# Loading ScalarE's activation tables by hand, with one set for exponential and logarithm

## The diff under test

The helper `fetch_table` and its dummy activations are gone. At the same places a table load is written by hand, which turns off the automatic ones. Where the exponential's set was loaded, a set that holds both exponential and logarithm is loaded. Nothing is loaded ahead of the logarithm, nor behind it.

```diff
+EXP_SET, GELU_SET, GELU_TANH_SET = "natural_log_exp_and_others", "gelu_and_others", "gelu_apprx_tanh_and_others"
...
-            fetched = [0]
-
-            def fetch_table(func):
-
-                fetched[0] += 1
-                act.activation(scratch[:, fetched[0]:fetched[0] + 1], scratch[:, 0:1], func)
-
...
                     act.activation(ekq[:, k, :], ps[k][:, 0:S], ACT.Exp, bias=minus_one[:, 0:1]).then_inc(sem("ekq_sb"), 1)
-                fetch_table(ACT.Gelu_apprx_tanh)
+                act.preload_act_table_set(GELU_TANH_SET)
...
                 act.activation(act1[:, :], ps[3][:, 0:D], ACT.Gelu_apprx_tanh).then_inc(sem("act_sb"), 1)
-                fetch_table(ACT.Exp)
+                act.preload_act_table_set(EXP_SET)
                 fetch_fold(n, 2)
 
             act.wait_ge(sem("scratch_made"), 2)
-            fetch_table(ACT.Exp)
+            act.preload_act_table_set(EXP_SET)
...
             act.activation(g_ln[:, :], g_exp[:, :], ACT.Ln, bias=1.0).then_inc(sem("g_ln_sb"), 1)
-            fetch_table(ACT.Exp)
...
-                fetch_table(ACT.Gelu)
+                act.preload_act_table_set(GELU_SET)
...
                 if l < LAYERS - 1:
-                    fetch_table(ACT.Exp)
+                    act.preload_act_table_set(EXP_SET)
                     act.wait_ge(sem("f3_ps"), l + 1)
```

## The computation

```python
def reference(x, ctx_1024, ...):          # x, ctx: (8, 128, 128)
    x = x + _L0_attn_ref(_layernorm(x), ...)      # 8 blocks: linear attention with elu, then a GELU MLP
    x = x + _L0_xattn_ref(_layernorm(x), ctx, ctx, ...)   # mLSTM cell with input and forget gates
    x = x + _L0_ffn_ref(_layernorm(x), ...)       # 6 layers: windowed attention, gated GELU MLP
    return x

# in each of the 8 blocks
    gelu = lambda t: jax.nn.gelu(t, approximate=True)
    fmap = lambda t: jax.nn.elu(t) + 1.0
    Q = fmap(x @ Wq[i] + bq[i]);  K = fmap(x @ Wk[i] + bk[i])
    ...
    attn_out = gelu(V @ Wo[i] + bo[i])
    x = _ln(attn_out + residual, ln1_s[i], ln1_b[i])
    h = gelu(x @ W1[i] + b1[i])
    ff_out = gelu(h @ W2[i] + b2[i])
    x = _ln(ff_out + residual, ln2_s[i], ln2_b[i])

# in the gates
    log_fg = jax.nn.log_sigmoid(fg)
    cs = jnp.cumsum(log_fg, axis=2)
    ...
    D = jnp.exp(log_D - max_log_D)
    normalizer = jnp.maximum(jnp.abs(jnp.sum(C, axis=-1, keepdims=True)), jnp.exp(-max_log_D))

# in each of the 6 layers
    attn = jax.nn.softmax(sim, -1)
    ...
    return a * jax.nn.gelu(gate, approximate=False) @ W2 + b2
```

## Where the time went without the edit

| what | before |
|---|---|
| time, median of 3 runs (us) | 313.24 (312.78 to 313.75) |
| time of the profiled execution (us) | 313.72 |
| its span, slowest core (us) | 311.9 (cores 310.2 to 311.9) |
| PE busy | 266.1 us, 85% |
| ACT (ScalarE) busy | 183.7 us, 59%, 478 instructions |
| DVE (VectorE) busy | 174.9 us, 56% |
| POOL (GpSimd) busy | 97.5 us, 31% |
| table loads at L521 | 29, 37.2 us in all, 1283 ns each |
| dummy activations at L521 | 29, 203 ns each |
| a further table load ahead of the logarithm, L566 | 1.28 us |
| a copy of 64x128 elements that nothing overlaps, L645 | 0.27 us |
| wait of ScalarE for VectorE behind the reload of the exponential (ahead of L569) | 2.10 us |
| L521 in the chain that ended last | 2% of the span |

### Its profile

How to read it: one execution, slowest core, us unless ns; L and a number is a source line. 1 busy time by engine, 2 the same in 40 slices (tenths; PEclk the granted TensorE clock), 3 DMA queues, 4 the chain that set the end, 5 groups by cost and what they waited for, 6 DMA issues and landing times.

```text
span 311.9 us, 4723 instructions; the slowest of 8 cores (310.2 to 311.9 us)
## 1 busy us (share of the span) xinstructions
PE 266.1 (85%) x1664; PEld 170.6 (55%) x1664; DVE 174.9 (56%) x514; ACT 183.7 (59%) x478; POOL 97.5 (31%) x149
## 2 busy tenths in 40 slices
PE   2998887988889887798889799979997998899886
PEld 1565454655556644344754475457456644754574
DVE  2434535335354324597459736972786388549743
ACT  1353533656657534159656955794678558756862
POOL 1010120101201010296019503930491069008800
PEclk9999999999999979999999999999999999999999
DMA  6999970030343000000013003200400050000000
GB/s 124 312 330 268 332 267 5 0 116 27 128 143 128 3 0 0 0 3 0 1 59 149 0 2 120 85 0 3 188 19 0 0 205 2 1 2 0 1 2 8
DMA packets 4633, 23.65 MB, mean 76 GB/s; under 512 B 897, under 2 KB 1793, under 8 KB 3073
## 3 DMA queue, kind: packets, MB, share of 16 engines
q1 hardware_dynamic: 4610, 23.36, 22.5%
HBM read 23.29 MB, written 0.07 MB: 75 GB/s over the span
## 4 chain that ended last, share of the span: by engine, by line
PE 36%; POOL 19%; DVE 18%; ACT 16%; issue 8%; DMA 1%; SPq 0%; POOLq 0%; DVEq 0%; ACTq 0%
PE ps L239 6%; PE ps L442 6%; POOL inv L943 6%; POOL wf L964 5%; PE ps L298 3%; ACT cc L610 3%; ACT dd L610 3%; POOL ln_r L912 2%; ACT L521 2%; PE ps L303 2%; PE ps L406 2%; POOL wf L968 2%; PE ps L233 2%; POOL inv L953 2%; PE ps L247 2%
## 5 line engine op out<-in xcount | busy, mean ns | idle before, releaser
L239 PE MATMUL ps<-ident_h 128*128 128x512 bf16 x247 | 68.1, 392 | 2.9 <-ACT cc L610 2.1
L912 POOL TENSOR_TENSOR ln_r<-mv,minus_half 128x1 f32<-128x1 f32 x25 | 13.6, 542 | 157.0 <-DVE mv L671 157.0
L943 POOL TENSOR_TENSOR inv<-ss,minus_half 128x4 f32<-128x4 f32 x42 | 42.1, 1019 | 1.0
L521 ACT ACT_TABLE_LOAD x29 | 37.2, 1283 | 1.2 <-PEq L1063 0.7
L239 PEld LDWEIGHTS ps<-ident_h 128*128 128x128 bf16 x247 | 22.1, 101 | 24.2 <-ACT cc L610 3.5
L442 PE MATMUL ps<-pt,w 128*128 128x128 f32 x192 | 25.1, 279 | 0.0
L397 PE MATMUL ps<-wvo,xs 128*128 128x512 f32 x48 | 23.6, 593 | 0.0
L442 PEld LDWEIGHTS ps<-pt,w 128*128 128x128 f32 x192 | 23.2, 191 | 0.2
L825 DVE TENSOR_TENSOR wf<-ps,tabs 128x512 f32<-128x512 f32 x36 | 23.0, 681 | 0.0
L387 PE MATMUL ps<-w,xs 128*128 128x512 f32 x36 | 19.6, 627 | 2.0 <-DVE wf L814 2.0
L706 DVE TENSOR_TENSOR yy<-act,ps 128x128 f32<-128x128 f32 x16 | 4.6, 288 | 28.9 <-ACT act L547 21.2
(11 more groups left out here) (185 smaller groups left out, 545.5 us busy)
## 6 DMA issues: line engine op xcount, KB each, us to landing
w<-in_w_dram SPq DMA_DIRECT2D x6, 1557.0 KB, 8.9
wf<-in_wf_dram SPq DMA_DIRECT2D x6, 1024.0 KB, 6.0
w<-in_w_dram SPq DMA_DIRECT2D x7, 768.0 KB, 14.6
w<-in_w_dram SPq DMA_DIRECT2D x1, 576.0 KB, 6.5
qks<-in_qk_scale_dram SPq DMA_DIRECT2D x1, 384.0 KB, 21.5
cst<-in_consts_dram SPq DMA_DIRECT2D x1, 320.0 KB, 7.3
w<-in_w_dram SPq DMA_DIRECT2D x1, 192.0 KB, 4.1
tok<-in_x_dram SPq DMA_DIRECT2D x1, 64.0 KB, 1.9
```

What stands on the lines that cost most here:

```text
L239: pe.matmul(ps[bank][:, :].rearrange("p (h t) -> p h t", h=4), ident_h[:, :], ident_h[:, :].unsqueeze(1).to_broadcast([128, 4, 128]), star ...
L521: act.activation(scratch[:, fetched[0]:fetched[0] + 1], scratch[:, 0:1], func)
L912: pool.tensor_tensor(ln_r[:, :], mv[:, 1:2], minus_half[:, :], ALU.pow).then_inc(sem("ln_rstd"), 1)
L943: pool.tensor_tensor(inv3[t][:, h], ss3[t][:, h], minus_half[:, :].to_broadcast([128, 4]), ALU.pow)\
```

## A guess before measuring

The prediction took the kernel as one dependent chain through all engines. Layers' ends 0.8, end of block 7 0.1 and gates 0.4 summed to 1.3 us, so 311.9 us, range 311.3 to 312.9.

## Timing with the edit

The kernel now needs 0.61% less time.

| | before | after |
|---|---|---|
| time, median of all six executions (us) | 313.54 (312.78 to 328.51) | 311.72 (311.41 to 311.95) |
| median without the one at 328.51 us | 313.34 (312.78 to 314.06) | 311.72 |
| ratio, 95% interval | | 0.9939 (0.9925 to 0.9953) |
| profiled execution's time and span (us) | 313.72, 311.9 | 311.74, 309.9 |
| PE busy (us) | 266.1 | 265.0 |

The change makes the kernel faster: 1.6 us by the medians 313.34 and 311.72, and 1.9 us, with an interval of 1.5 to 2.4 us, by the ratio. 31 instructions are gone from ScalarE: 29 dummies and two table loads.

What follows compares the result with a forecast made beforehand.

Steps and rivals of the forecast that it cites:

- three terms of the sum: The predicted gains: 0.8 us at five layers' ends, 0.1 us at block 7's last weight copies, 0.4 us in the gates.
- Blocks: In the eight blocks: nothing gained, as after load and dummy ScalarE still waits 1.57 us for TensorE.
- Gates: Before the matmul on lf: four fillers cap the gain at 0.4 us; 0.9 us of the 1.28 us load go nowhere.
- the reload of the exponential: Behind the logarithm: it lies in a 2.1 us wait for VectorE, so removing it gives nothing.
- Five layers' ends: Without the dummy xs is shorter, near 0.27 us; the queries' matmuls start about 0.16 us earlier, 0.8 us over five layers.
- End of block 7: The same dummy stands ahead of the last weight copies of block 7; removing it gains 0.1 us.
- The other side: At layers' ends: joint set's load exceeds 1.28 us; at 1.9 us, five times 0.6 us give 314.9 us; slower: chance 0.05.

## Review

### Why the prediction was right, and where it was not

The forecast was 311.9 us, a gain of 1.3 us, in a range of 311.3 to 312.9 us. Measured were 311.72 us, a gain of 1.6 us by the medians (313.34 before) and of 1.5 to 2.4 us by the ratio's interval. The time lies in the range and the direction was right, but of the three terms of the sum two had the wrong size, in opposite directions (0.4 for 0.94 us, 0.8 for 0.47 us). That the total came out near is in part luck.

**The main cause** is the table load removed ahead of the logarithm in the gates. Below, the gates' time is taken on ScalarE from the start of its first instruction there (g_abs) to the start of the large exponential behind the logarithm (dd). With the joint set alone, and 28 of the 29 dummies kept, it was 4.60 instead of 5.54 us, and the kernel took 311.88 us (ratio 0.9955). With the dummies alone removed and that load kept, the gates stayed at 5.54 us and the traces gave 0.44 us elsewhere; the kernel took 312.43 us (ratio 0.9972). With the loads by hand and nothing else, it took 313.23 us, the same as before (ratio 1.0012).

**Blocks: nothing gained, as ScalarE still waits for TensorE behind load and dummy.** Right: 90.06 us before and 90.05 after; the wait grew from 1.57 to 1.78 us.

**Gates: 0.4 us, capped by the filler matmuls. The mechanism held, the size did not: it was 0.94 us.** lf is what VectorE makes of the logarithm, and TensorE's matmul on it (L347) stands behind four filler matmuls. The step that failed took TensorE's idle time between these fillers and that matmul, 0.42 us, for the gain. That number came from the slowest core, whose granted clock was 0.80 on average from 108 to 116 us; it reached its fillers 0.81 us after g_abs had started, a core at full clock 0.55 us after. On such a core the idle time was 0.67 us. On top of it the matmul starts before the modelled end of the filler ahead of it (116.22 against 115.36 + 1.03 = 116.39), 0.17 us, and its weight load now runs under the fillers (0.28 instead of 0.39 us), 0.11 us: 0.67 + 0.17 + 0.11 = 0.95. So the prediction also left out of its term what the matmul gains when TensorE has not stood idle ahead of it. That the fillers hold back the rest was right: with one filler instead of four the gates' time fell further to 4.26 us, so that load and fillers together gave 5.54 - 4.26 = 1.28 us, one load, and the kernel took 311.12 us. That the reload of the exponential costs nothing was right as well: kept, it still had 2.31 us of waiting behind it.

**Five layers' ends: 0.16 us each, 0.8 in all. They gave 0.09 to 0.11 each, 0.47 in all.** The step that failed expected xs, the copy that ends a layer, to take the 0.27 us of a lone copy of the same shape once no dummy stood ahead of it. It took 0.36 us. xs adds a bias held per partition, the lone copy does not; with xs as a plain copy it took 0.27 us right behind the load. So only the later start that the dummy had caused came back: from the load's start to the end of xs it was 1.75 us before and 1.66 us after. The 0.16 us was itself a little high. The prediction's own times, 160.63 and 160.49, are 0.14 us apart, and with the bias left out, so that xs did take 0.27 us, a layer was 0.13 us shorter than before (29.87 and 29.74 us). The Trainium skill, on its page "ScalarE: Activation LUTs" under "What ACT_TABLE_LOAD costs", says that "each `[128,1]` pointer operand adds ≈ 93 ns" to an activation; the trace agrees, with 0.36 against 0.27 us on 64 partitions.

**End of block 7: 0.1 us.** Right: 0.09 us.

**The other side: a slower load of the joint set.** It did not occur: each load of the set took 1283 ns, as before. The same section of the Trainium skill's page "ScalarE: Activation LUTs" states about 1283 ns for every set, which the trace bears out, and 2.66 us for a whole switch with a drain; here a switch cost about 1.3 us, as with the load kept ScalarE had its next activation running 1.29 us after the load's start (115.11 and 116.40), and the measurement decides.

**What the sum lacks.** The stretches of the median core give 1.5 us, the lower end of the measured 1.5 to 2.4 us. What the device time gained beyond them is in how far the slowest core lies behind the median core. On the chip where most variants ran, the span of the median core, by the median of all executions, fell by 1.1 us with the joint set alone, by 0.6 us with the dummies alone gone and by 1.9 us with the change and one filler, near the 0.94, 0.44 and 1.8 us of the stretches; the span of the slowest core fell by 1.5, 1.0 and 2.3 us. The slowest core is at least 0.8 us above the median core of its execution in 28 of 41 executions with the kernel before or its loads by hand alone, and in 7 of 25 with any variant that drops the dummies, the logarithm's load or both (9 of 11 and 6 of 19 on that one chip). The three profiles of the first kind have, on 4 of their 24 cores, the lower of the two clock levels for some 3 us from about 112 us on, ahead of g_abs, where it costs 0.9 to 1.1 us; the five profiles of the second kind have it there on none of 40 cores, and further on, from 122 to 128 us, on 6, where it cost 0.1 us at most. That this is what the rest of the gain is made of fits these counts, but it is not shown: the joint set alone changes no stretch of the traces ahead of g_abs, and still its profile had no such fall. Why the fall came there less often is open.

### What to carry to other kernels

Here a removed wait was worth what the next engine had been idle for at that place, on a core at full clock, plus what its weight load won by running ahead (0.67 + 0.17 + 0.11 us). Filler matmuls of a fixed number held back the rest (0.34 us), so check their number with any change that makes the awaited data earlier. Check with the clock of the stretch which core a small idle time is read from. A dummy activation behind a table load cost about 0.1 us here where something waited behind the load, and nothing elsewhere. Take an activation's duration from one with the same operands, not only the same shape.

### What the runs showed of the hardware

- A table load written by hand took as long as one put in by the compiler: 1283 ns each, for the sets of the exponential, the logarithm, both together and the two forms of GELU, and the next activation starts 0.01 to 0.02 us behind the load's end.
- Activations overlap: behind the dummy of 0.20 us the next one starts after 0.11 us. A bias held per partition added 0.09 us (0.36 against 0.27 us for 64x128).
- TensorE fell to the lower of its two levels, 1.2 GHz, on single cores, at three places: from about 112 us, after two waits of 0.62 and 0.28 us between short matmuls, around 124 us, both times for some 3 us (8 us at a mean of 0.79), and in the last 2 us. Five fillers around 112 us took 2.25 us instead of 1.24. What it cost depended on the place: 0.9 to 1.1 us from 112 us on, 0.1 us at most around 124 us, and next to nothing at the end (27.74 to 27.82 us from the last xs to ScalarE's last instruction on all cores of all runs). Around 112 us other cores did the same work with the same waits and kept the full clock.
